# A second sum bank, a shared projection bank and longer lags in the state-space scan loop of a decoder kernel

**Trace summary.** One profiled execution on the slowest core, in us unless ns is written; L12 is line 12 of the kernel. 1 busy time (PEld: TensorE's weight loads), 2 busy tenths in 40 slices (PEclk: granted clock), 3 DMA queues, 4 the chain that ended last, 5 costly groups with the idle time before them and its releaser, 6 DMA issues.

```text
span 182.4 us, 3193 instructions; the slowest of 8 cores (179.8 to 182.4 us)
## 1 busy us (share of the span) xinstructions
PE 150.6 (83%) x877; PEld 119.8 (66%) x877; DVE 113.4 (62%) x221; ACT 88.8 (49%) x243; POOL 73.9 (41%) x85
## 2 busy tenths in 40 slices
PE   0398775997599979999899998897598978999850
PEld 0397774985388858849588887441387944888740
DVE  0037547969989899536899823349968363346442
ACT  1135536669995839755456520022447735133701
POOL 7904069625358549822256972202536200000000
PEclk9999999699879999999999999999889999999995
DMA  6799999996100100000000000199999700000001
GB/s 123 222 300 349 259 343 308 287 324 135 58 0 14 49 0 2 4 0 0 0 0 0 5 0 0 22 324 255 321 272 392 296 0 0 0 0 0 4 0 57
DMA packets 6753, 21.54 MB, mean 118 GB/s; under 512 B 3248, under 2 KB 3504, under 8 KB 5840
## 3 DMA queue, kind: packets, MB, share of 16 engines
q1 hardware_dynamic: 5152, 10.23, 19.9%
q0 software_dynamic: 864, 11.01, 18.6%
q10 hardware_dynamic: 720, 0.09, 0.3%
HBM read 21.07 MB, written 0.26 MB: 117 GB/s over the span
## 4 chain that ended last, share of the span: by engine, by line
PE 59%; DVE 16%; issue 9%; DMA 6%; ACT 5%; SPq 1%; POOL 1%; DVEq 1%; ACTq 0%; POOLq 0%
PE bank L1007 12%; PE bank L1223 7%; DMA wx<-in_w_x 6%; PE bank L988 6%; PE bank L1177 4%; PE bank L1073 4%; PE bank L1016 3%; PE bank L1244 3%; PE bank L1205 2%; PE bank L1155 2%; PE bank L1163 2%; DVE du L681 2%; PE bank L948 2%; DVE state L713 1%; SPq L245 1%
## 5 line engine op out<-in xcount | busy, mean ns | idle before, releaser
L361 POOL TENSOR_TENSOR prod<-state,c_all 128x512 f32<-128x512 f32 x32 | 41.2, 1301 | 31.8 <-DVE state L713 31.7
L481 ACT ACTIVATE decay<-dt,neg_a 128x126 f32<-128x126 f32 x128 | 39.3, 387 | 8.9 <-DVE state L713 4.9
L713 DVE TENSOR_TENSOR_SCAN state<-decay,bank 128x512 f32<-128x512 f32 x32 | 37.9, 1209 | 3.5 <-PE bank L988 1.8
L1007 PEld LDWEIGHTS bank<-prod,ident 128*128 128x128 f32 x256 | 30.8, 194 | 1.7 <-issue 1.2
L1007 PE MATMUL bank<-prod,ident 128*128 128x128 f32 x256 | 31.7, 277 | 0.0
L988 PE MATMUL bank<-diag_hi,du_t 128*128 128x512 f32 x32 | 16.7, 521 | 2.7 <-DVE state L713 2.0
L928 PE MATMUL bank<-xt,win 128*128 128x128 f32 x64 | 9.7, 318 | 7.3 <-DMA win<-in_w_in 7.3
L636 DVE SCALAR_TENSOR_TENSOR xs<-bank,cw,xs 128x126 f32<-128x126 f32 (+2 forms) x24 | 6.9, 340 | 13.5 <-ACT xs L424 13.0
L928 PEld LDWEIGHTS bank<-xt,win 128*128 128x128 f32 x64 | 9.2, 231 | 7.3 <-issue 7.3
L988 PE MATMUL bank<-diag_lo,du_t 128*128 128x512 f32 x32 | 13.1, 408 | 0.0
L396 POOL TENSOR_TENSOR eq<-xq,qr 128x512 f32<-128x512 f32 x8 | 8.3, 1041 | 10.1 <-DVE qr L835 8.9
(11 more groups left out here) (165 smaller groups left out, 284.6 us busy)
## 6 DMA issues: line engine op xcount, KB each, us to landing
win<-in_w_in SPq DMA_DIRECT2D x8, 512.0 KB, 12.0
gw<-in_gate_w POOLq DMA_DIRECT2D x2, 1792.0 KB, 17.4
uw<-in_up_w POOLq DMA_DIRECT2D x2, 1792.0 KB, 13.9
dw<-in_down_w POOLq DMA_DIRECT2D x2, 1792.0 KB, 20.9
wout<-in_w_out SPq DMA_DIRECT2D x1, 2048.0 KB, 15.2
gs_bc<-in_gate_s SPq DMA_DIRECT2D x1, 896.0 KB, 16.0
c<-in_ctx SPq DMA_DIRECT2D x4, 128.0 KB, 3.3
xt<-in_x_t SPq DMA_DIRECT2D x1, 256.0 KB, 3.6
```

The lines of the kernel that those rows point to most:

```text
L361: pool.tensor_tensor(prod[:, q % PRING, :, b * L:(b + 1) * L], state[:, u % SRING, :, :], c_all[:, h * GH:(h + 1) * GH, b * L:(b + 1) * L] ...
L481: ins = act.activation(decay[:, q % DRING, :, n, 1:L], dt[:, d, :].rearrange("p (b l) -> p b l", b=BC)[:, :, 1:L], ACT.Exp, scale=neg_a[:, ...
L713: dve.tensor_tensor_scan(state[:, u % SRING, :, :].rearrange("p n l -> p (n l)"), decay[:, q % DRING, b, :, :].rearrange("p n l -> p (n l) ...
L1007: mm = pe.matmul(to, ident[:, :], prod[:, q % PRING, n, :], start=False, stop=(h == NH - 1 and n == GH - 1))
```

**Timings so far.**

- time, median of 3: 184.19 us
- profiled execution, its own time: 183.95 us
- its span, slowest core (of 179.8 to 182.4): 182.4 us
- busy: TensorE / VectorE / ScalarE / GpSimd: 150.6 / 113.4 / 88.8 / 73.9 us
- scan loop in the trace: about 46 to 117 us
- L1007 matmuls of the sums, 256: 31.7 us busy
- L713 scans, 32: 37.9 us busy, 1209 ns each
- L361 products on GpSimd, 32: 41.2 us busy, 1301 ns each
- L988 drives, high and low part: 16.7 and 13.1 us busy
- L1016 output projection: 8.3 us busy

**Task.**

```python
proj = hidden_states @ W_in.T                      # x and gate, 1024 channels each
x = silu(causal_conv4(x)); ssm = x @ W_x.T         # ts (32), B (16), C (16), each RMS-normed
dt = softplus(ts @ W_dt.T + b_dt)
A = -exp(A_log)                                    # 1024 channels x 16 states
def step(state, inp):                              # over the 64 tokens
    dA = exp(dt_t[..., None] * A)
    state = state * dA + (dt_t * u_t)[..., None] * B_t[:, None, :]
    y = einsum('bdn,bn->bd', state, C_t)
y = (ys + x * D) * silu(gate)
out = y @ W_out.T
```

**Change tried.** The sum bank becomes two (bank 2 and bank 4), taken in turn by channel block. The output projection moves from bank 4 to bank 7, which dt, du and their transpositions hold until step 19; so no projection stands ahead of step 20, and y is kept for all eight blocks. The sums stand one step later in TensorE's list (LAG 2 to 3), y one more behind them in VectorE's (GATED_LAG), and the projection one more in TensorE's (OUT_LAG). The ring of products has four places instead of three. For the pairs of blocks made in the loop, dt moves from 8 to 10 steps ahead, the softplus from 7 to 9, du from 5 to 7, and the transposition from 4 to 5, each with a first step that it cannot pass. The products take the place of diag_d in memory that the feed-forward weights use later. `HALVED` is empty, so `halve` never runs.

```diff
--- before.py
+++ after.py
@@ -33,8 +33,9 @@
 FC = FF // P
 FGROUPS = [(0, 512), (512, 512), (1024, 512), (1536, 256)]
 TILES = KC * BC
-DRING, SRING, PRING, QRING = 3, 4, 3, 4
-LAG, GATED_LAG, OUT_LAG = 2, 1, 2
+DRING, SRING, PRING, QRING = 3, 4, 4, 4
+LAG, GATED_LAG, OUT_LAG, OUT_FIRST = 3, 2, 3, 20
+HALVED = range(0)
 GATED = 4
 WARM = 5
 LN_EPS, RMS_EPS = 1e-5, 1e-6
@@ -56,7 +57,8 @@
     "pe": [("key", 0, 2), ("key", 1, 2), ("key", 2, 4), ("key", 3, 4), ("pos", 0, 7), ("pos", 1, 7), ("pos", 2, 9),
            ("pos", 3, 9), ("ctx", 0, 11), ("ctx", 1, 11), ("ctx", 2, 12), ("ctx", 3, 12), ("mat", 0, 14), ("mat", 1, 14)]}
 
-PREP = {"pe": {"dt": -8, "turn": -4}, "act": {"soft": -7, "turn": -4}, "dve": {"soft": -7, "du": -5}}
+PREP = {"pe": {"dt": (-10, 0), "turn": (-5, 4)}, "act": {"soft": (-9, 1), "turn": (-5, 4)},
+        "dve": {"soft": (-9, 1), "du": (-7, 2)}}
 DT_PARTS = [(0, 1), (1, 1)] + [(2 * p, 2) for p in range(1, PAIRS)]
 DT_CHUNKS = [first for first, _ in DT_PARTS] + [DC]
 
@@ -71,8 +73,12 @@
 
 
 def prep_work(engine, step):
-    return [(name, e) for e in range(2, len(DT_PARTS)) for name, after in PREP[engine].items()
-            if NH * BC * DT_PARTS[e][0] + after == step]
+    return [(name, e) for e in range(2, len(DT_PARTS)) for name, (after, first) in PREP[engine].items()
+            if max(NH * BC * DT_PARTS[e][0] + after, first) == step]
+
+
+def out_step(d):
+    return max(NH * BC * (d + 1) - 1 + LAG + OUT_LAG, OUT_FIRST + d)
 
 
 def decoder(nc, x_tok, x_t, ctx, ctx_t, w_in, conv_w, conv_b, w_x, w_dt, b_dt, a_log, d_skip, w_out,
@@ -88,8 +94,8 @@
 
 
 
-        drive_ps, sum_ps, out_ps, att_ps, prep_ps = [bank[0], bank[1], bank[3]], bank[2], bank[4], bank[5:7], bank[7]
-        c_ps = [sum_ps, out_ps]
+        drive_ps, sum_ps, att_ps, prep_ps = [bank[0], bank[1], bank[3]], [bank[2], bank[4]], bank[5:7], bank[7]
+        c_ps, out_ps, down_ps = sum_ps, prep_ps, bank[4]
 
 
         ident, ones = sb("ident", [P, P]), sb("ones", [P, P])
@@ -106,8 +112,8 @@
         uw_mem.close()
         loop_mem = whole.enter_context(ExitStack())
         decay = sb("decay", [P, DRING, BC, GH, L], F32, loop_mem)
-        diag_d = sb("diag_d", [P, DC, P], F32, loop_mem)
-        sb("uw_rest", [P, KC * FF - DRING * GH * P - DC * P])
+        prod = sb("prod", [P, PRING, GH, P], F32, loop_mem)
+        assert (DRING + PRING) * GH * P <= KC * FF
         mt = [sb(f"mt{j}", [P, KC, P]) for j in range(BC)]
         x1 = sb("x1", [P, H])
         bn, mv, rstd = sb("bn", [P, KC, 6]), sb("mv", [P, 2]), sb("rstd", [P, 1])
@@ -133,10 +139,10 @@
             return sb(name, shape, dt, scan_mem)
 
         diag_hi, diag_lo = lb("diag_hi", [P, BC, NS, L], F32R), lb("diag_lo", [P, BC, NS, L], F32R)
-        prod = lb("prod", [P, PRING, GH, P])
+        diag_d = lb("diag_d", [P, DC, P])
         c_all = lb("c_all", [P, NS, P])
         wout = lb("wout", [P, DC, H])
-        xt, xs, sg, y = lb("xt", [P, KC, P]), lb("xs", [P, DC, P]), lb("sg", [P, DC, P]), lb("y", [P, 2, P])
+        xt, xs, sg, y = lb("xt", [P, KC, P]), lb("xs", [P, DC, P]), lb("sg", [P, DC, P]), lb("y", [P, DC, P])
         dt = lb("dt", [P, DC, P])
         log1 = lb("log1", [P, 2, 2, P])
         du, du_hl = lb("du", [P, 2, P]), lb("du_hl", [P, 2, BC, 2, L])
@@ -361,6 +367,13 @@
                 pool.tensor_tensor(prod[:, q % PRING, :, b * L:(b + 1) * L], state[:, u % SRING, :, :],
                                    c_all[:, h * GH:(h + 1) * GH, b * L:(b + 1) * L], ALU.mult).then_inc(prod_done, 1)
 
+            def halve(q):
+
+                pool.wait_ge(prod_done, BC * (q + 1))
+                part = prod[:, q % PRING, :, :]
+                pool.tensor_tensor(part[:, 0:GH // 2, :], part[:, 0:GH // 2, :], part[:, GH // 2:GH, :],
+                                   ALU.add).then_inc(half_done, 1)
+
             def key_maxima(j):
 
                 pool.wait_ge(nkm_done, j + 1)
@@ -376,6 +389,8 @@
                         key_maxima(j)
                 if s >= 1:
                     products(s - 1)
+                    if s % BC == 0 and s // BC - 1 in HALVED:
+                        halve(s // BC - 1)
                 if s == 2 * NH * BC:
 
                     pool.wait_ge(gate_full, 2)
@@ -718,9 +733,7 @@
             def gated_sum(d):
                 dve.wait_ge(prod_used, NH * (d + 1))
                 dve.wait_ge(gate_done, d // 4 + 1)
-                if d >= 2:
-                    dve.wait_ge(y_used, d - 1)
-                dve.tensor_tensor(y[:, d % 2, :], sum_ps[:, 0:P], sg[:, d, :],
+                dve.tensor_tensor(y[:, d, :], sum_ps[d % 2][:, 0:P], sg[:, d, :],
                                   ALU.mult).then_inc(y_done, 1)
 
             def keys(name, j, c):
@@ -993,28 +1006,33 @@
             def sum_states(q):
 
                 d, h = q // NH, q % NH
-                to = sum_ps[:, 0:P]
+                to = sum_ps[d % 2][:, 0:P]
                 if h == 0:
 
                     if d == 0:
-                        pe.wait_ge(cbc_done, NG - 1)
+                        pe.wait_ge(cbc_done, NG)
                         pe.wait_ge(diag_d_done, 1)
-                    if d > 0:
-                        pe.wait_ge(y_done, d)
+                    if d >= 2:
+                        pe.wait_ge(y_done, d - 1)
                     pe.matmul(to, diag_d[:, d, :], xs[:, d, :], start=True, stop=False)
                 pe.wait_ge(prod_done, BC * (q + 1))
-                for n in range(GH):
+                left = GH
+                if q in HALVED:
+                    pe.wait_ge(half_done, HALVED.index(q) + 1)
+                    left = GH // 2
+                for n in range(left):
                     mm = pe.matmul(to, ident[:, :], prod[:, q % PRING, n, :],
-                                   start=False, stop=(h == NH - 1 and n == GH - 1))
+                                   start=False, stop=(h == NH - 1 and n == left - 1))
                 mm.then_inc(prod_used, 1)
 
             def project_out(d):
                 pe.wait_ge(y_done, d + 1)
                 if d == 0:
                     need(pe, "wout")
-                    pe.wait_ge(cbc_done, NG)
-                mm = pe.matmul(out_ps[:, :], y[:, d % 2, :], wout[:, d, :], start=(d == 0), stop=(d == DC - 1))
-                mm.then_inc(out_full if d == DC - 1 else y_used, 1)
+                    pe.wait_ge(du_t_done, len(DT_PARTS))
+                mm = pe.matmul(out_ps[:, :], y[:, d, :], wout[:, d, :], start=(d == 0), stop=(d == DC - 1))
+                if d == DC - 1:
+                    mm.then_inc(out_full, 1)
 
             def fill(name):
 
@@ -1142,9 +1160,9 @@
                     keys(name, j, c)
                 if s >= LAG and (s - LAG) % BC == BC - 1 and s - LAG < UNITS:
                     sum_states((s - LAG) // BC)
-                done = s - LAG - OUT_LAG + 1
-                if done >= NH * BC and done % (NH * BC) == 0:
-                    project_out(done // (NH * BC) - 1)
+                for d in range(DC):
+                    if out_step(d) == s:
+                        project_out(d)
             for c in range(KC):
                 keys("ctx", BC - 1, c)
 
@@ -1202,7 +1220,7 @@
 
             pe.wait_ge(q_sub, TILES)
             for _ in range(WARM):
-                pe.matmul(out_ps[:, :], ones[:, :], x1[:, :], start=True, stop=True)
+                pe.matmul(down_ps[:, :], ones[:, :], x1[:, :], start=True, stop=True)
             pe.wait_ge(x2_done, 1)
             for k in range(KC):
                 mm = pe.transpose(prep_ps[:, k * P:(k + 1) * P], u2[:, k * P:(k + 1) * P], ident[:, :])
@@ -1241,7 +1259,7 @@
                     need(pe, "dw")
                 for f in range(f0 // P, (f0 + w) // P):
                     for part in (hid_hi, hid_lo):
-                        mm = pe.matmul(out_ps[:, :], part[:, f, :], dw[:, f, :],
+                        mm = pe.matmul(down_ps[:, :], part[:, f, :], dw[:, f, :],
                                        start=(f == 0 and part is hid_hi), stop=(f == FC - 1 and part is hid_lo))
                 if n == len(FGROUPS) - 1:
                     mm.then_inc(down_full, 1)
...
```

More of the change, by code:

```diff
@@ L179, in need @@
                 engine.wait_ge(landed[n], 16 * parts.get(n, 1))
-        const_step, const_done, pad_done, y_used, wdt_zero = (
-            sem("const_step"), sem("const_done"), sem("pad_done"), sem("y_used"), sem("wdt_zero"))
+        const_step, const_done, pad_done, wdt_zero = (
+            sem("const_step"), sem("const_done"), sem("pad_done"), sem("wdt_zero"))
         neg_step, ones_r_done, wk_hi_done, wk_lo_done, g8_done = (
@@ L198, in decoder @@
             sem("du_t_full"), sem("du_t_done"))
-        decay_done, drive_full, scan_done, prod_done, prod_used = (
-            sem("decay_done"), sem("drive_full"), sem("scan_done"), sem("prod_done"), sem("prod_used"))
+        decay_done, drive_full, scan_done, prod_done, half_done, prod_used = (
```

(3 more changed lines are left out.)

**Predicted.** TensorE was taken to bound the scan loop (46 to 117 us) by its work plus waits, with VectorE setting the pace early. 1.4 us saved less 1.0 us given back, some 0.4 to 0.8 us gained: 183.6 us, between 181.9 and 185.2.

**Outcome.** Change in run time: +0.89%.

The changed kernel takes 185.86 us (median of 7 runs, 185.06 to 186.12) against 184.27 us for the kernel before in the same series: a ratio of 1.0089, with a 95% interval of 1.0058 to 1.0121. It is slower by 0.9%. The profiled execution took 186.1 us; its slowest core, core 7, spans 184.6 us, the seven others 180.6 to 182.6 us.

The account below looks back on a forecast made before the run.

Parts of the forecast that it names:

- VectorE and TensorE are both nearly full early: First 20 us of the scan loop: VectorE busy 9.20 and 9.17 us of 10, so scans set TensorE's pace.
- four waits of TensorE: In the scan loop: waits for du_hl 1.0, y 0.9, a scan 0.3, mt 0.4 us, all reached by the change.
- Two waits: TensorE's 1.8 us for du_hl and 0.6 us for a scan, taken to lie ahead of the loop.
- two projections leave the early stretch: Two of eight projections move to step 20 and later, leaving 1.7 us of TensorE's early order empty.
- the later sum costs half a sum: Sum of states one step later: 0.9 us of TensorE work leaves the early stretch that VectorE sets.
- VectorE can shorten its early stretch: Early in the scan loop VectorE can shorten its stretch by little more than its idle time, 1.6 us.
- the same sum: TensorE's early idle time grows 1.7 + 0.9 - 1.6 = 1.0 us, set against 1.4 us of waits saved.
- 1.4 us saved: TensorE's loop waits fall by 2.6 us less the 1.0 + 0.2 that VectorE's stretch already holds.
- The other side that I named: VectorE's early stretch does not shorten, its gaps being latencies: 185.3 us; chance of slower by over 0.2%: 0.26.
- 2.6 us of moved work: Projections and half a sum leaving TensorE's early stretch, paid in full if VectorE does not shorten it.

**Why the prediction was wrong.**

The prediction was 183.6 us in a range of 181.9 to 185.2, with a gain of 0.4 to 0.8 us; measured are 185.86 us, 0.9% slower.

**The main cause.** The sums stand one step later in TensorE's list, and that puts the first sum of channel block 2 behind TensorE's last long wait for VectorE instead of in front of it. With that one sum put back up a step, and nothing else undone, the kernel takes 184.53 us in place of 185.86 (0.3% above the kernel before in place of 0.9%); with the very first sum put back in its stead it takes 185.73 us. With all sums back up it takes 184.24 us (0.6 us of the difference comes from the order of the last projections), and the later sums alone, put into the kernel before, make it 187.55 us against 184.2.

**How one sum costs over a microsecond.** Until about 67 us VectorE sets the pace (9.2 to 9.5 us busy in every 10), afterwards TensorE does. Work in front of the last wait is free, work behind it is paid. That is the one half. The other is the clock. Without the sum, TensorE waits for two scans, 1.0 to 1.4 and 1.7 us, with about a microsecond of work between, and then its clock may fall to 1.2 GHz in the part where TensorE is full: on one core of eight in the profiled execution of the changed kernel, on all eight with only the sums a step later in the kernel before (there behind one wait of 2.4 us for du_hl), on none with that sum put back. The profile's windows show the fall as a granted clock of 0.56 to 0.86 between 64 and 72 us. In the changed kernel it costs 1.1 us (95.2 against 94.1 us for the stretch from dt's input to the loop's output, on two cores that both had an earlier fall near 33 us); where it lasts about 7 us, in the changed kernel with nine matmuls of no use in an early gap or with the very first sum put back up, it costs 2.7 us (95.0 against 92.3). The metric is the slowest core, so that one such core is enough.

**Step by step.**
- That VectorE and TensorE are both nearly full early, and TensorE alone later: right, and it was the reason for the loss as well.
- That four waits of TensorE, 2.6 us together, go away: right for the 2.3 us of du_hl, y ahead of a sum, and mt, none of which is in the trace after. But waits for scans came in their place, 5.9 us against 0.9, and over 44 to 118 us the total on an ordinary core is 6.5 us against 5.7 before. Two waits were left out as lying ahead of the loop, 1.8 us for du_hl and 0.6 us for a scan; the scans run from about 32 us, and these waits end at 47 and 48 us. Their place is taken by one wait of 3.2 us, and filling that brings nothing.
- That two projections leave the early stretch and are paid later, 1.7 us: too high by itself. With the projections alone held back in the kernel before, the stretch on cores with the full clock is 0.6 us longer; the kernel takes 185.22 us, about 1 us more than before, with runs from 184.47 to 186.7 us.
- That the later sum costs half a sum, 0.9 us: this is the step that failed. I took an average over the loop, but the loss is decided at one place, the last wait, and there a whole sum, about 1.9 us, changed sides. Put back alone, it gave 0.5 us on ordinary cores, since another wait, 1.22 us for ScalarE, came in its place. With all sums back up that wait does not come, and cores without a late fall of the clock or one near 33 us have 89.5 us in place of 92.3; 0.6 us of these 2.8 are the wait for the last y. The rest of the 1.3 us of the kernel's time, some 0.8 us, I put down to the clock.
- That VectorE can shorten its early stretch by 1.6 us, its idle time: this failed too. From the first scan to the end of TensorE's last long wait it is 33.2 us in place of 33.7 on cores 0 of the two traces, and 35.0 in place of 35.3 on cores that had the fall near 33 us: 0.3 to 0.5 us.
- Put together, as an estimate: with 0.6 us for the projections, 1.9 for the sum and 0.4 for VectorE, the same sum gives 2.1 us more idle time against 1.4 us saved, 0.7 us slower. An ordinary core is 0.6 us slower. What is beyond that I put down to the clock of the slowest core.
- The clock was not in the sum at all. I had read the 0.83 of the window from 46 to 56 us and left it there. That fall is indeed harmless: with nine matmuls of no use that keep the clock up until 60 us the stretch stays at 92.3 us. The new one, where TensorE is full, is not.
- The other side that I named, 185.3 us if VectorE does not shorten its stretch, was nearly right about VectorE, which shortened it by 0.3 to 0.5 us. Its size came near the measured 185.86 us by luck: it counted 2.6 us of moved work with half a sum in it, and no clock.

**What each part does.** Later sums cost. Projections held back cost 0.6 us in the kernel before, on cores with the full clock. Earlier dt and du bring no gain alone (184.3 to 184.8 us in the kernel before), and they are not the cause of the loss (taken out of the changed kernel 185.15 to 187.08 us). On ordinary cores the whole change makes the stretch 0.6 to 0.8 us longer (91.5 to 91.8 before, 92.2 to 92.4 after), and the rest is on the slowest core. The change without the later sums makes such cores 2.2 us faster than before (89.5 against 91.7), but in that trace four of eight cores have a late fall of the clock, after one wait of 1.9 to 2.3 us, and the kernel's time is that of the kernel before. What the second sum bank alone is worth stays open. So does how much of the 1.6 us is the projections' in the changed kernel itself.

**What to carry to other kernels.**

Where two engines bound a loop one after the other, find the last place at which the busier one of the later part still waits for the other. Moving work across that place costs up to its full length, less what later waits for a third engine take up; moving it about in front of it cost nothing here, even out of or into a gap of 3.2 us. When lags or steps are shifted, look at which operation changes sides there, not at the average. And look at every core's clock right behind the last waits, not at that of one: where TensorE is the bottleneck next, a fall there is paid in full. When cores of two kernels are compared, compare cores with the same falls of the clock; an early one shifted the times by 1.6 to 1.8 us here, as much as the whole change.

**What the runs showed of the hardware.**

- The clock of TensorE fell at two waits of 1.42 and 1.68 us with about 1 us of work between them, on five of eight cores of the same program with the same waits (the changed kernel with nine matmuls of no use in an early gap), and stayed down for about 7 us; three cores kept 1.00. At one wait of 1.9 to 2.3 us, in the changed kernel with all sums back up, it fell on four of eight, and behind one wait of 2.4 us, in the kernel before with only the sums a step later, on eight of eight, each time for about 3 us. The Trainium skill, "TensorE: Matmul & The Clock Gate", section "What's actually happening", calls the slower level the default and says that the point at which the clock rises depends on where the work lands in time. The five and three cores would fit such a dependence for the fall as well; no run here shows that it is the reason.
- A fall of the clock cost nothing where VectorE set the pace. With it (44 to 48 us, granted clock 0.50) and without it (1.00) the stretch was 92.3 us. Near 33 us, where sixteen matmuls of TensorE took 3.3 to 3.4 us in place of 1.95, it cost 1.6 to 1.8 us.
- At the higher level the drive's second matmul (128x512) takes 0.39 us in the timeline, and in a row one starts every 0.23 us; at the lower level it is 0.63 and 0.43 us.
